# Graph attention: transposes ahead of the score on TensorE, block copy ahead of the mask step on VectorE

## The diff under test

In each step TensorE issues the transposes of unit s before the score of unit s + 5, not after it. VectorE copies its half of block s before the mask step of unit s + 5, not after it. ScalarE, GpSimd and the DMA queue keep their orders, and no instruction is added or taken away.

```diff
                 for s in range(U):
+                    transposes(b, s)
                     if s + AHEAD < U:
                         score(b, s + AHEAD)
                     elif not last:
                         score(b + 1, s + AHEAD - U)
-                    transposes(b, s)
                     if s % QT in (0, 2):
...
                         if what in "vo":
                             prep_out(b + n, what, arg)
+                    take_block(b, s)
                     if s + AHEAD < U:
                         mask_and_min(b, s + AHEAD)
                     elif not last:
                         mask_and_min(b + 1, s + AHEAD - U)
-                    take_block(b, s)
                     if s + AHEAD - 1 < U:
                         invert_sum(b, s + AHEAD - 1)
```

## The computation

```python
h = jnp.maximum(_layernorm(x, axis=-1), 0.0)
q = (h @ Wq + bq).reshape(b, n, H, HD)
k = (h @ Wk + bk).reshape(b, n, H, HD)
v = (h @ Wv + bv).reshape(b, n, H, HD)
scores = jnp.einsum('bqhd,bkhd->bhqk', q, k) / jnp.sqrt(jnp.float32(HD))
scores = scores + (1.0 - adj)[None, None, :, :] * -1000000000.0
attn = jax.nn.softmax(scores, axis=-1)
out = jnp.einsum('bhqk,bkhd->bqhd', attn, v).reshape(b, n, d)
return x + out @ Wo + bo
```

## Baseline

| What | Before |
| --- | --- |
| Time, median of 3 runs | 1294.19 us (1292.21 to 1294.32) |
| Profiled execution, its own time | 1290.98 us |
| Profiled execution, its span | 1289.2 us |
| TensorE busy | 1217.3 us (94%) |
| VectorE busy | 1074.5 us (83%) |
| ScalarE busy | 1035.8 us (80%) |
| GpSimd busy | 713.8 us (55%) |

### Its profile

How to read it: one execution, slowest core, us unless ns; L and a number is a source line. 1 busy time by engine, 2 the same in 40 slices (tenths; PEclk the granted TensorE clock), 3 DMA queues, 4 the chain that set the end, 5 groups by cost and what they waited for, 6 DMA issues and landing times.

```text
span 1289.2 us, 36935 instructions
## 1 busy us (share of the span) xinstructions
PE 1217.3 (94%) x12672; PEld 672.0 (52%) x12672; DVE 1074.5 (83%) x2346; ACT 1035.8 (80%) x1793; POOL 713.8 (55%) x651
## 2 busy tenths in 40 slices
PE   6799999999899998999989999899998999999987
PEld 4445555555455554555545555455554555555544
DVE  5798888988789887998879978799787997888885
ACT  3788788888788886888878888788887888887885
POOL 3667455664547644576455754557445674454543
PEclk9899999999999998999999999999999999999999
DMA  7441224313143131432315222243123322224101
GB/s 227 150 107 34 67 67 107 92 35 87 48 108 91 46 88 36 113 86 60 75 39 133 79 51 75 57 111 91 34 75 89 100 71 54 63 64 111 42 2 50
DMA packets 70338, 100.34 MB, mean 78 GB/s; under 512 B 10496, under 2 KB 36352, under 8 KB 70144
## 3 DMA queue, kind: packets, MB, share of 16 engines
q1 hardware_dynamic: 70144, 97.82, 29.0%
HBM read 22.28 MB, written 8.39 MB: 24 GB/s over the span
## 4 chain that ended last, share of the span: by engine, by line
PE 88%; DVE 6%; issue 4%; SPq 1%; DMA 1%; DVEq 0%; ACT 0%; ACTq 0%
PE block_t L397 24%; PE scores L385 21%; PE parts L413 20%; PE prep L337 10%; PE prep L344 5%; PE prep L361 5%; DVE ring L533 3%; PE prep L350 2%; DVE probs_t L547 2%; SPq L234 1%; PE prep L331 1%; DMA k<-ring 0%; PE block_t L361 0%; PE block_t L337 0%; DVE rowmin L533 0%
## 5 line engine op out<-in xcount | busy, mean ns | idle before, releaser
L690 POOL TENSOR_SCALAR ring<-ring,rowinv 128x1024 f32<-128x1024 f32 x512 | 574.6, 1124 | 541.0 <-DVE rowinv L539 528.5
L533 DVE CUSTOM_DVE_ANT_0 ring<-scores,mask 128x1024 f32<-128x1024 f32 x512 | 625.1, 1221 | 178.1 <-PE scores L385 168.3
L626 ACT ACTIVATE ring<-ring,rowmin 128x1024 f32<-128x1024 f32 x512 | 590.0, 1152 | 92.9 <-DVE rowmin L533 81.9
L385 PE MATMUL scores<-k,q 128*128 128x512 f32 x1024 | 417.4, 489 | 21.4 <-issue 18.0
L397 PEld LDWEIGHTS block_t<-ident,ring 64*128 64x128 f32 x8192 | 303.2, 140 | 232.2 <-issue 232.2
L635 ACT COPY probs_t<-block_t 128x512 f32<-128x512 f32 x512 | 300.0, 586 | 135.3 <-PE block_t L397 134.5
L397 PE MATMUL block_t<-ident,ring 64*128 64x64 f32 x8192 | 367.1, 229 | 36.0 <-DVE probs_t L547 29.3
L547 DVE COPY probs_t<-block_t 128x512 f32<-128x512 f32 x512 | 351.2, 686 | 3.9 <-PE block_t L397 3.8
L385 PEld LDWEIGHTS scores<-k,q 128*128 128x128 f32 x1024 | 169.4, 191 | 268.3 <-DVE rowmin L533 140.9
L413 PE MATMUL parts<-probs_t,v 128*32 128x512 f32 x2048 | 276.5, 613 | 0.8 <-DVE probs_t L547 0.8
L626 ACT ACTIVATION_READ_ACCUMULATOR ring<-ring,rowmin 128x1 f32 x512 | 96.2, 188 | 0.0
(11 more groups left out here) (55 smaller groups left out, 426.8 us busy)
## 6 DMA issues: line engine op xcount, KB each, us to landing
q<-split SPq DMA_DIRECT2D x248, 128.0 KB, 2.7
k<-split SPq DMA_DIRECT2D x240, 128.0 KB, 2.7
xh<-in_x_dram SPq DMA_DIRECT2D x32, 256.0 KB, 4.1
res<-in_x_dram SPq DMA_DIRECT2D x32, 256.0 KB, 3.0
out_dram<-res SPq DMA_DIRECT2D x32, 256.0 KB, 2.1
mask<-in_adj_dram SPq DMA_DIRECT2D x8, 512.0 KB, 6.8
k<-ring SPq DMA_DIRECT2D x16, 128.0 KB, 2.8
q<-ring SPq DMA_DIRECT2D x8, 128.0 KB, 2.8
```

Of the source, the lines that this page charges most:

```text
L385: mm = pe.matmul(scores[u % 2][:, n * QH:(n + 1) * QH], q4[half][:, j, qt * P:(qt + 1) * P], k4[g][:, j, n * QH:(n + 1) * QH], start=True, ...
L533: dve.tensor_tensor_reduce(ring[:, slot, :], scores[u % 2][:, :], mask[:, half * QT + qt, :], 1.0, 3.4e38, ALU.add, ALU.min, rowmin[:, slo ...
L626: act.activation(ring[:, slot, :], ring[:, slot, :], ACT.Exp, bias=rowmin[:, slot:slot + 1], scale=-1.0, accum_out=rowsum[:, slot:slot + 1 ...
L690: pool.tensor_scalar(ring[:, slot, :], ring[:, slot, :], rowinv[:, slot:slot + 1], 1.0, ALU.mult, ALU.mult).then_inc(probs_ready, 1)
```

## Timing with the edit

The edit cost 9.0% of the run time.

The changed kernel takes 1410.57 us (median of 4 runs, 1408.74 to 1411.02) against 1293.6 us before (median of 4 runs, the three listed above and one more): a ratio of 1.0903, 95% interval 1.0884 to 1.0922, or 117 us more.

A forecast was written before the change was run, and what follows sets the result against it. TensorE was taken to bound the loop before (busy 94%), a two-unit loop through ScalarE after. 61 + 36 - 25 - 29 = +43 us gave about 1337 us; predicted 1335 us, 1274 to 1378 in 8 of 10 cases.

The forecast's parts named there:

- The loop: Two units, from transposes through score, mask step, exponential and ScalarE's copy back to transposes: 4.75 us against TensorE's 4.51.
- the 0.10: In the two-unit chain, the estimated time from ScalarE's copy back to TensorE's transposes: 0.10 us.
- Its excess over TensorE: Two-unit chain against TensorE's own pace: 0.24 us longer in each of 256 pairs, 61 us.
- The 25 us: Some 9 of 64 units per batch element carry attention and projection pieces; TensorE is longer there: about 25 us back.
- ScalarE's other pieces: ScalarE's copy of the parts, 0.56 us, stands in the chain 128 times: 72 us, half counted, 36.
- The waits that vanish: TensorE's transposes waiting for VectorE's copy of the previous block: 29.3 us, most should go, 29 us back.

## Afterwards

### Why the prediction was wrong in size and right in direction

The main cause of the loss is a loop of waits through ScalarE. With both edits, the mask step of unit s + 5 can start only when unit s has been transposed; ScalarE does the exponential of s + 5 ahead of its copy of block s + 1; and the transposes of s + 2 wait for that copy. The loop takes 4.80 us for two units, and TensorE alone needs 4.47. With both edits kept and only the exponential done one step later, the kernel took 1276.38 us in place of 1410.57. That TensorE is slower in its new order is thereby ruled out as the main cause.

**The loop.** The prediction named this loop and put it at 4.75 us; the traces show 4.80. Its parts were mis-sized in ways that nearly cancel: transposes to score took 0.65 us, not 0.71, and ScalarE's copy to the next transposes took 0.25 us, not the 0.10 that was put there without a row to show it. This step was right.

**Its excess over TensorE: the step that failed.** The prediction took 0.24 us in 256 pairs of units, 61 us, less 25 us for pairs in which a step carries both an attention and a projection piece (long steps), where TensorE is longer than the loop: 36 us in all. Measured it is 92 us: with ScalarE's other pieces moved behind its copy, so that they leave the loop, the kernel took 1368.18 us, and with the loop broken by the late exponential 1276.38. What was too small:

- The excess per pair is 0.33 us, not 0.24 (4.80 against 4.47). In steps 2 to 33 and 40 to 62 a middle batch element loses 7.4 us, some 59 us in eight such elements; 0.33 us in each of the 20 pairs there without a long step is 6.6 of the 7.4.
- The 25 us were too much even by the prediction's own 0.24: nine hidden pairs in each of eight elements are 17 us. That long steps hide the loop is right for most of them: steps 12 and 13 take 5.51 us with the loop and without.
- Steps 34 to 39, where x's normalised rows are transposed for the next element, lose 2.96 us an element, about 23 us in all (17.73 against 14.77 us in one element). The prediction had nothing for them. The trace puts 2.4 of the 2.96 us down to a second wait behind the exponential: TensorE's next projection piece needs the one PSUM tile that ScalarE empties only after its exponential and its copy. No run tried that wait by itself.

**ScalarE's other pieces.** The prediction counted 36 us, half of the copies of the parts (the attention products), and left the projection pieces out. Moving all of them behind ScalarE's copy of the block gave 42 us back. Near, but by a wrong count and so by luck: of the 64.3 us of them in the changed kernel's chain of waits only 19.4 us are copies of the parts. After the move the chain still holds 22.3 us of such pieces, now at other places in it; 64.3 - 22.3 is the 42 us gained.

**The waits that vanish.** The prediction gave 29 us back for TensorE's old waits on VectorE's copy. They did vanish (0.2 us are left with both edits, 5.2 with the loop broken), but with the loop broken the kernel is only 15 us faster than before. Of the 29.3 us, 10.2 lay in the first batch element and 9.6 in the last, and there the kernel with the loop broken is 5.1 and 7.0 us shorter. The six elements between had 1.4 to 2.3 us each, and the four in the middle are no shorter (157.0 to 157.9 us before, 157.1 to 158.1 with the loop broken). There TensorE's long steps take 3.36 us where the old order has 3.16 (step 12), which eats what the waits and the shorter steps give.

In sum, from run to run: 92 for the excess, 42 for ScalarE's pieces, less 15 for the waits is 119 us, where the prediction had 36 + 36 - 29 = 43. The measured loss is 117 us by the first comparison, with the kernel before at 1293.6 us, and 119 by the one with these runs, where it took 1291.41. The range, to 1378 us, was too narrow for a sum whose largest term was a small difference between two long chains.

### What to carry to other kernels

When one engine's order is changed in a pipeline of in-order engines, follow each closed chain of waits all the way round, count how many units it advances in one turn, and divide its length by that: the largest quotient is the pace. The same 4.8 us chain is harmless over three units and binding over two. A difference of 0.3 us between such a chain and the busiest engine is too small to size from one place in the trace: follow a whole turn of the outer loop, since every short piece that stands between two instructions of the chain is paid there. And an edit that breaks a loop in one order of the other engines can cost time in another: the late exponential gained 134 us with both edits and lost 73 us without them.

### What the hardware showed that was not expected

The hand-over to TensorE's transposes differs by the engine that copies: 0.26 us after the end of ScalarE's copy (710.54 + 0.56 to 711.36), and 0.09 us after VectorE's (808.32 + 0.69 to 809.10 in the kernel with TensorE's order alone). The chain of waits lists ScalarE's as 0.24 us of issue in the two turns shown at 731.94 and 737.22 us. And TensorE's long steps cost 0.2 us more when the score follows the transposes (3.36 against 3.16 us in step 12), with the same instructions. From the start of the projection piece to that of the next group pass 1.06 us there when the transposes come next, and 0.78 us when a score does; why is open.
